# Waiting for the landing of each tile's row scatter before the next tile's is issued

## The chip, the cores and the metric

The kernel runs on one core of one Trainium2 chip. The metric is the device time of one execution in microseconds (us). Engines are named as the profile names them: PE (TensorE matmuls), PEld (TensorE weight loads), DVE (VectorE), ACT (ScalarE), POOL (GpSimd), SP (SyncE, which here only issues transfers). A name with a q (POOLq, ACTq, SPq) is an instruction of the engine's sequencer: a wait on semaphores, an increment, or the issue of a transfer.

## The reference, cut to what matters

Eight layers are applied to 4096 tokens (16 sequences of 256) of width 128. The second and the fourth are the same mixture of experts, and the change lies in them:

```python
x = x + attention(layernorm(x))              # 1
x = x + experts(layernorm(x))                # 2: below
x = x + gated_linear_recurrence(layernorm(x))# 3
x = x + experts(layernorm(x))                # 4: below, same weights
...                                          # 5 to 8: mamba, ffn, rope attention, ffn

def experts(x):                              # 4096 x 128
    probs = sigmoid(x @ router_w.T + expert_bias)        # 160 experts
    top_w, top_idx = top_k(probs, 8)
    top_w = 2.5 * top_w / (sum(top_w) + 1e-9)
    routed = sum over the 8 chosen e of top_w[e] * (silu(x @ w_gate[e].T) @ w_down[e].T)
    return routed + silu(x @ w_gate_shared.T) @ w_down_shared.T
```

## The kernel before, in words

The 4096 tokens are 32 tiles of 128 (`TILES`), in two halves of 16 tiles (`HALVES`, `HTILES`). The mixture runs twice (`run` 0 and 1). In each run and half, these stages follow one another:

1. Routing. PE, ACT and DVE make the router's probabilities, the eight choices and their weights (`route_half`), and then for each token and choice the row of a table in which it is to stand (`place`, `rows_of_slots`, which writes `SLOTS` at line 1985 and signals `s_idx`, four tiles at a time). The normalised tokens stand in `XNH` (signal `e_xn`).
2. Dispatch, on POOL (`dispatch`, lines 2022 to 2030). For each of the 16 tiles there are eight indirect transfers, one for each choice, each of which writes 128 rows of 512 bytes (64 KB) from `XNH` to `slot_rows[h]` in device memory. All eight of tile t raise the semaphore `d_rows[h][t % 4]` by 16 when they land; so four semaphores are used in turn, each four times in a half. POOL waits only for `e_xn` and `s_idx` before a tile, and `stand` (line 161) increments a semaphore that nobody waits for.
3. Experts (`experts_scalar`, `experts_tensor`, `experts_sync`, `results_out`). 72 groups of 4 tiles of the table: ACT's queue loads each group from `slot_rows[h]` (line 2078), PE transposes it (line 2207) and multiplies (lines 2246 and 2256), ACT and DVE empty the banks, ACT's queue stores to `slot_results[h]` (line 2094). SP brings in the experts' weights (lines 2119 and 2123). Ahead of the first load of a half, ACT waits in line 2097 until every dispatch transfer of that half has landed, since the table's rows are mixed from all tokens.
4. Gather, on POOL (`gather`, line 2040). The results' rows come back by indirect transfers, eight for each tile, and DVE adds them up with their weights (`sum_rows`, line 2010).

POOL has one order for all of it, in each run: dispatch of half 0, dispatch of half 1, gather of half 0, gather of half 1. ACT and PE run the experts of half 0 and then of half 1. So the dispatch of half 0 runs ahead of the experts, the dispatch of half 1 runs beside the experts of half 0, and the gather of half 0 beside the experts of half 1. In run 0 the routing of both halves comes ahead of the experts; in run 1 the routing, places and dispatch of half 0 are laid beside the recurrence layer, and those of half 1 come behind it.

Ahead of stage 3 stand these lines of `experts_scalar`:

```python
            for j in range(TPI):
                act.wait_ge(d_rows[h][j].sem, d_rows[h][j].end(run))
            for g in range(UNROLL):
                load(g)
```

and POOL's order is this one:

```python
            for run in range(2):
                for h in range(HALVES):
                    dispatch(pool, run, h)
                for h in range(HALVES):
                    gather(pool, run, h)
```

`at(run, i)` of a signal is the value that its semaphore has when step i of that run is complete; for `d_rows`, which counts 128 for a tile (8 transfers by 16) and starts from 0, it is 128 times the tiles so far.

Of the kernel before, what the change touches and what calls it, by code (L numbers as in the profile page):

```python
# [18 lines left out]
TPI = 4  # L19
# [34 lines left out]
def program(nc, a):  # L54
    ctx = ExitStack()
    with ctx:
# [5 lines left out]
        def signal(name, per=1, steps=STEPS, start=START):  # L62
            s = Signal(nc, ctx, name, per, steps, start)
            signals.append(s)
            return s
# [92 lines left out]
        def stand(eng):  # L158


            eng.sem_inc(stood, 1)
# [1537 lines left out]
        HTILES = TILES // HALVES  # L1699
# [106 lines left out]
        d_rows = [[signal(f"d_rows{h}{j}", 16 * TOPK, HSTEPS, start=0) for j in range(TPI)] for h in range(HALVES)]  # L1806
# [211 lines left out]
        def slots_of(t, k):  # L2018

            return SLOTS[:, t // TPI * TPI + TPI - 1 - t % TPI, k:k + 1]  # L2020

        def dispatch(pool, run, h):

            for t in range(HTILES * h, HTILES * h + HTILES):
                pool.wait_ge(e_xn.sem, e_xn.at(run, t // TPI))
                pool.wait_ge(s_idx.sem, s_idx.at(run, t // TPI))
                stand(pool)
                for k in range(TOPK):
                    pool.indirect_dma_start(out=slot_rows[h], out_offset=bass.IndirectOffsetOnAxis(ap=slots_of(t, k), axis=0),  # L2029
                                            in_=XNH[:, t], in_offset=None).then_inc(d_rows[h][t % TPI].sem, 16)  # L2030
# [318 lines left out]
        def middle_gpsimd(pool):  # L2349

            pool.wait_ge(cleared, 16 * HALVES)
# [5 lines that stand above are left out]
# [267 lines left out]
```

## Time and profile before

| | |
|---|---|
| median of 3 runs | 2437.4 us (2435.34 to 2440.62) |
| the profiled execution | 2440.62 us, its span from first to last instruction 2438.8 us |
| PE / PEld / DVE / ACT / POOL busy | 1592.2 / 1099.7 / 1357.6 / 961.1 / 1079.9 us |
| dispatch transfers (line 2029) | 512, in 4 stretches of 128 |
| gather transfers (line 2040) | 512, in 4 stretches of 128 |

The profile is of one execution, the slowest of the three. Shares of busy time are means over stages with different limits; what a wait costs is read from the chain of work that ended last, which is followed back from the last instruction, and from the instructions in order of time around it.

### The profile page before, as it was taken

The numbers are of one execution on the slowest core, as the hardware profiler recorded it, in microseconds if no ns is written. First come the engines' busy times: TensorE is split into PE (matmuls) and PEld (weight loads), VectorE is DVE, ScalarE is ACT, GpSimd is POOL, SyncE is SP. The second block draws the span as 40 slices with busy tenths as digits, with TensorE's granted clock in tenths as the row PEclk, the third lists the DMA queues.
The fourth block names the chain that finished last, engine by engine and source line by source line (L and its number), as shares of the span: only waits on it lengthen the run. The fifth ranks groups of instructions, "written<-read, shape, count | busy, mean of one in ns | idle before, by whom it ended". The sixth has DMA issues, their size and how long they took to land.

```text
span 2438.8 us, 40618 instructions
## 1 busy us (share of the span) xinstructions
PE 1592.2 (65%) x14020; PEld 1099.7 (45%) x14020; DVE 1357.6 (56%) x3644; ACT 961.1 (39%) x1757; POOL 1079.9 (44%) x1177
## 2 busy tenths in 40 slices
PE   3776342378788654455688788443435798888985
PEld 2554241256566444344466555321334345445544
DVE  3555883243255559668532355665347656666646
ACT  2663010134344431231243344369944334434334
POOL 2100277777477576677776577677012000000001
PEclk8997555689888865565798999766767679988997
DMA  7997111499999511211699999211000000000001
GB/s 226 245 368 283 36 50 52 157 316 364 317 359 342 199 53 48 69 50 51 227 361 341 319 357 362 89 51 49 1 0 0 1 1 2 1 1 2 1 1 35
DMA packets 276793, 352.97 MB, mean 145 GB/s; under 512 B 68624, under 2 KB 161104, under 8 KB 276432
## 3 DMA queue, kind: packets, MB, share of 16 engines
q10 hardware_dynamic: 83984, 153.13, 17.7%
q1 hardware_dynamic: 159840, 130.08, 17.4%
q0 software_dynamic: 32768, 67.17, 8.4%
q8 instruction: 114, 1.87, 0.3%
q14 instruction: 87, 0.71, 0.1%
HBM read 201.35 MB, written 167.51 MB: 151 GB/s over the span
## 4 chain that ended last, share of the span: by engine, by line
PE 37%; DVE 20%; ACT 13%; DMA 12%; issue 9%; POOL 6%; SPq 3%; ACTq 0%; DVEq 0%; POOLq 0%
DMA arena<-expert_blocks 11%; ACT arena L1144 6%; POOL slot_rows L2029 5%; PE psum L2256 4%; PE psum L2246 4%; PE psum L448 4%; PE psum L2207 3%; PE psum L1595 2%; SPq L2123 2%; PE psum L1576 2%; DVE X L2010 2%; PE psum L432 2%; PE psum L427 2%; ACT arena L1446 1%; PE psum L1592 1%
## 5 line engine op out<-in xcount | busy, mean ns | idle before, releaser
L2029 POOL DMA_INDIRECT slot_rows<-arena,SLOTS x512 | 512.8, 1002 | 277.9 <-issue 277.6
L2040 POOL DMA_INDIRECT arena<-slot_results,SLOTS x512 | 492.6, 962 | 246.8 <-issue 153.4
L1994 DVE COPY arena<-psum 128x512 f32<-128x512 f32 x288 | 197.1, 690 | 450.6 <-PE psum L2256 338.9
L2083 ACT ACTIVATE arena<-psum 128x512 f32<-128x512 f32 x288 | 172.1, 598 | 522.1 <-PE psum L2246 327.7
L169 POOL TENSOR_SCALAR rstd<-mv 128x4 f32<-128x4 f32 x32 | 6.8, 212 | 616.2 <-DVE mv L581 615.9
L2246 PE MATMUL psum<-arena 128*64 128x128 f32 x2304 | 206.7, 304 | 88.4 <-DMA arena<-expert_blocks 86.5
L2207 PE MATMUL psum<-ident,arena 128*128 128x128 f32 x1152 | 210.3, 311 | 82.5 <-DMA arena<-slot_rows 81.2
L2256 PE MATMUL psum<-arena 64*128 64x128 f32 x2304 | 224.0, 318 | 22.9 <-DVE arena L1994 22.9
L2256 PEld LDWEIGHTS psum<-arena 64*128 64x128 f32 x2304 | 166.0, 203 | 76.9 <-issue 73.0
L2246 PEld LDWEIGHTS psum<-arena 128*64 128x64 f32 x2304 | 131.5, 147 | 147.5 <-DMA arena<-expert_blocks 102.8
L2207 PEld LDWEIGHTS psum<-ident,arena 128*128 128x128 f32 x1152 | 135.4, 154 | 125.7 <-issue 71.1
L2010 DVE SCALAR_TENSOR_TENSOR X<-arena,WEIGHTS,X 128x128 f32<-128x128 f32 x512 | 179.7, 352 | 16.8 <-DMA arena<-slot_results,SLOTS 0.6
L1144 ACT ACTIVATE arena<-arena 128x1 f32<-128x1 f32 x510 | 150.0, 294 | 16.3
L1337 DVE TENSOR_REDUCE arena<-psum 128x1 f32<-128x128 f32 x256 | 74.1, 290 | 101.5 <-PE psum L1595 96.7
L606 PE MATMUL psum<-ident,XN 128*128 128x128 f32 x192 | 39.7, 343 | 139.1 <-DVE XN L594 121.6
L2090 ACT ACTIVATE arena<-psum 128x256 f32<-128x256 f32 x288 | 110.7, 384 | 42.7 <-PE psum L2256 30.7
L1446 ACT ACTIVATE arena<-psum 128x1536 f32<-128x1536 f32 x64 | 92.8, 1450 | 80.0 <-PE psum L432 80.0
L1338 DVE TENSOR_REDUCE arena<-psum 128x1 f32<-128x256 f32 x256 | 105.9, 414 | 0.0
L448 PE MATMUL psum<-arena 128*32 128x256 f32 (+1 forms) x1536 | 92.7, 347 | 8.6 <-ACT arena L1446 5.3
L606 PEld LDWEIGHTS psum<-ident,XN 128*128 128x128 f32 x192 | 27.8, 175 | 152.4 <-issue 78.6
L427 PE MATMUL psum<-arena 51*128 51x256 bf16 (+1 forms) x384 | 65.5, 289 | 40.9 <-ACT arena L349 23.2
L448 PE MATMUL psum<-arena,ones 128*32 128x256 f32 (+1 forms) x1536 | 88.7, 335 | 0.0
(253 smaller groups left out, 3048.9 us busy)
## 6 DMA issues: line engine op xcount, KB each, us to landing
arena<-slot_rows ACTq DMA_DIRECT2D x288, 256.0 KB
slot_results<-arena ACTq DMA_DIRECT2D x288, 256.0 KB
arena<-expert_blocks SPq DMA_DIRECT2D x512, 96.0 KB
slot_rows<-zeros SPq DMA_DIRECT2D x2, 18432.0 KB, 80.4
arena<-own_blocks SPq DMA_DIRECT2D x44, 256.0 KB
slot_rows<-arena,SLOTS POOLq DMA_INDIRECT x512, 2.2
arena<-slot_results,SLOTS POOLq DMA_INDIRECT x512
expert_blocks<-in_expert_w SPq DMA_DIRECT2D x1, 7680.0 KB, 25.9
```

Source lines behind the costliest of these rows:

```text
L427: pe.matmul(psum[:, bank, 0:256], kt[0:k, 0:128], qt[0:k, :], start=True, stop=False, skip_group_check=True)
L448: mm = pe.matmul(psum[32 * r:32 * r + 32, 3, 256 * half + lo:256 * half + hi], ones4[:, head_of(n, r) % 4, :] if half else vp(kt, head_of( ...
L1144: act.activation(H[:, g, t:t + 1], U[:, g, t:t + 1], ACT.Tanh, bias=H[:, g, t - 1:t]).then_inc(m_h[g], 1)
L1446: act.activation(PR2[:, g % 2], psum[:, 4:8, 0:384], ACT.Exp, scale=DH ** -0.5).then_inc(r_exp.sem, 1)
L1994: dve.tensor_copy(YSB[:, p].rearrange("p (c h) d -> p h c d", h=2), psum[:, first:first + 2, 0:256].rearrange("p h (c d) -> p h c d", c=2) ...
L2010: dve.scalar_tensor_tensor(X[:, t, :], GATHERED[:, j, k], WEIGHTS[:, t, k:k + 1], X[:, t, :], ALU.mult, ALU.add).then_inc(g_sum.sem, 1)
L2029: pool.indirect_dma_start(out=slot_rows[h], out_offset=bass.IndirectOffsetOnAxis(ap=slots_of(t, k), axis=0), in_=XNH[:, t], in_offset=None ...
L2040: pool.indirect_dma_start(out=GATHERED[:, n % TPI, k], out_offset=None, in_=slot_results[h], in_offset=bass.IndirectOffsetOnAxis(ap=slots_ ...
L2083: act.activation(XSBT[:, g % 2], psum[:, g % 2, :], ACT.Copy).then_inc(c_xt.sem, 1)
L2207: mm = pe.transpose(psum[:, p % 2, P * q:P * q + P], XSB[:, p, q], ident[:])
L2246: mm = pe.matmul(psum[lo:lo + INTER, 2 + 5 * (p % 2), o:o + P], gate_of(g, q), XSBT[:, p % 2, P * q:P * q + P], start=True, stop=True, ski ...
L2256: mm = pe.matmul(psum[:, 3 + 2 * (p % 2) + q % 2, c:c + P], HEB[lo:lo + INTER, p % 2, c:c + P], down_of(g, q), start=True, stop=True, skip ...
```

## The change

Before the transfers of each tile but the first of a half, POOL also waits until all eight transfers of the tile before have landed. There are 15 such waits in each of the four dispatches, 60 in all.

```diff
             for t in range(HTILES * h, HTILES * h + HTILES):
                 pool.wait_ge(e_xn.sem, e_xn.at(run, t // TPI))
                 pool.wait_ge(s_idx.sem, s_idx.at(run, t // TPI))
+                if t % HTILES:
+                    pool.wait_ge(d_rows[h][(t - 1) % TPI].sem, d_rows[h][(t - 1) % TPI].at(run, (t - 1) % HTILES // TPI))
                 stand(pool)
                 for k in range(TOPK):
                     pool.indirect_dma_start(out=slot_rows[h], out_offset=bass.IndirectOffsetOnAxis(ap=slots_of(t, k), axis=0),
```

## Rows read from the trace of the kernel before

**Rows 1.** The page: the chain that ended last, by line (share of span).

```profile
DMA arena<-expert_blocks 11%; ACT arena L1144 6%; POOL slot_rows L2029 5%; PE psum L2256 4%; PE psum L2246 4%; PE psum L448 4%; PE psum L2207 3%; PE psum L1595 2%; SPq L2123 2%; PE psum L1576 2%; DVE X L2010 2%; PE psum L432 2%; PE psum L427 2%; ACT arena L1446 1%; PE psum L1592 1%
```

**Rows 2.** By stretch: us; busy us (instructions) of PE, PEld, DVE, ACT, POOL; clock, DMA share, GB/s.

```profile
286.00:456.00 170.00, 47.09 (x207) 33.35 (x206) 89.23 (x287) 10.72 (x18) 130.34 (x129) 0.54 0.14 50
456.00:641.00 185.00, 149.28 (x1440) 109.97 (x1440) 69.08 (x117) 71.75 (x145) 126.28 (x128) 0.87 0.95 324
```

**Rows 3.** Chain in order of time, end of run 0's first dispatch: start, us, what.

```profile
449.07 0.96 POOL slot_rows L2029
450.05 0.04 POOLq L161
...
450.33 0.96 POOL slot_rows L2029
...
454.12 2.25 DMA slot_rows<-arena,SLOTS
...
456.47 2.73 DMA arena<-slot_rows
...
459.44 2.95 PE psum L2207 x12
```

**Rows 4.** Line 2029 in 286 to 456: its transfers from issue to landing.

```profile
DMA to landing us min/median/max: 2.2/2.2/3.4
```

**Rows 5.** Chain in order of time, where POOL leaves a wait for the indices.

```profile
285.41 0.20 DVE SLOTS L1985
...
285.64 0.04 POOLq L2026
...
285.73 0.04 POOLq L161
...
286.64 1.22 POOL slot_rows L2029
```

**Rows 6.** Instructions in order of time: half 1's last dispatch, first loads, first gather.

```profile
620.06 0.96 POOL L2029 DMA_INDIRECT slot_rows<-arena,SLOTS  x1 [0.30 <-issue]
641.26 3.04 ACTq L2078 DMA_DIRECT2D arena<-slot_rows  x4
646.08 0.98 POOL L2040 DMA_INDIRECT arena<-slot_results,SLOTS  x1 [25.06 <-DMA slot_results<-arena]
```

**Rows 7.** The same of run 1: first loads of either half.

```profile
1169.13 1.98 ACTq L2078 DMA_DIRECT2D arena<-slot_rows  x4
1354.77 2.82 ACTq L2078 DMA_DIRECT2D arena<-slot_rows  x4
```

**Rows 8.** Chain in order of time at run 1's first expert group.

```profile
1172.38 2.95 PE psum L2207 x12
```

**Rows 9.** POOL's queue q0, 456 to 641: packets, MB, share of 16 engines.

```profile
q0 software_dynamic: 4096, 8.40, 11.9%
```

**Rows 10.** POOL's queue q0 from 286 to 400, to 500 and to 610.

```profile
q0 software_dynamic: 2656, 5.44, 13.9%
...
q0 software_dynamic: 5086, 10.43, 13.9%
...
q0 software_dynamic: 7786, 15.97, 13.7%
```

**Rows 11.** Line 2029 in the same stretches: instructions, duration ns, first and last start.

```profile
L2029 POOL DMA_INDIRECT slot_rows<-arena,SLOTS x85: 954/958/2128, 286.6 to 399.8; - x85
...
L2029 POOL DMA_INDIRECT slot_rows<-arena,SLOTS x161: 954/958/2128, 286.6 to 499.0; - x161
...
L2029 POOL DMA_INDIRECT slot_rows<-arena,SLOTS x248: 954/958/2128, 286.6 to 610.0; - x124
```

**Rows 12.** Chain in order of time: first loads of half 1, in either run.

```profile
642.19 6.71 DMA arena<-slot_rows
...
1354.77 4.97 DMA arena<-slot_rows
```

## The prediction

> **What bounds the kernel now.** The page's chain comes first. In it the dispatch (line 2029) is 5% of the span, and most of the rest of the expert layers is the arrival of experts' weights [rows 1]. So POOL's issuing is on the path somewhere; the question is in which of the four dispatches. The stretches answer it [rows 2]. Run 0's half-0 dispatch has a stretch of 170 us of its own in which POOL issues 129 instructions (128 of the dispatch and one more) while DMA is at 0.14; in run 1 the same stretch ends with the first load at 1169.13 [rows 7]. The half-1 dispatch lies inside the experts of half 0, where DMA is at 0.95: transfers bound that stretch, and POOL's work is cover only.
>
> The chain at the end of run 0's first dispatch then shows the path to the us [rows 3]: POOL issues, the last transfer takes 2.25 us to land, at 456.37, ACT leaves its wait in line 2097 and issues the first load in 0.1 us, the load takes 2.73 us, PE starts at 459.44. Nothing there is slack: each us that this dispatch grows delays the experts by a us. Run 1 has nearly the same: first load at 1169.13 [rows 7], so its data are there at about 1169.13 + 2.97 = 1172.10 (2.97 is 459.44 - 456.47), and PE starts at 1172.38 [rows 8]. The slack is 0.3 us.
>
> For half 1 there is slack. Run 0's last dispatch instruction starts at 620.06 and lands a few us later, and the load that needs it goes out at 641.26 [rows 6]. From first load to first load the experts of half 0 take 641.26 - 456.47 = 184.8 us in run 0 and 1354.77 - 1169.13 = 185.6 us in run 1 [rows 3, 6, 7]. That is the cover that a slower half-1 dispatch has.
>
> **The change part by part.** It adds 60 waits and moves nothing. Behind the waiting instruction on POOL there are only the rest of the dispatches and then the gathers; who waits for those is ACT (first loads) and DVE (`sum_rows`).
>
> *One wait with DMA idle.* Now an instruction follows the one before by 0.96 + 0.30 = 1.26 us, across a tile's border too, since POOL's sequencer runs its increment in that gap [rows 3]. After the change the next start comes after the landing of the last transfer of the tile, 2.24 us after its start (median 2.2 in [rows 4], 2.25 for the one in [rows 3]), and after POOL has left its wait. What leaving a wait costs is shown where POOL waited for the indices: SLOTS ends at 285.61, the first transfer's instruction starts at 286.64, 1.03 us later, in which two POOLq instructions stand [rows 5]. With the third wait sharing the second POOLq instruction, only one of them lies behind the landing: 0.02 + 0.04 + 0.87 = 0.93, and I take 0.95. The lower bound is 0.30, the gap between two instructions that wait for nothing. So a border takes 2.24 + 0.95 = 3.19 us in place of 1.26: 1.93 more (1.28 with the lower bound). I use 1.91, since 0.93 + 2.24 - 1.26 = 1.91 is the sum of the rows alone.
>
> *Half 0's dispatch.* 15 borders x 1.91 = 28.7 us in run 0, all on the path. In run 1 the same less 0.3 of slack, 28.4. Sum 57.1.
>
> *Half 1's dispatch.* It starts right behind half 0's, 1.1 us before the first load (454.12 + 1.26 = 455.38 against 456.47 [rows 3]), and this stays so, since its first tile doesn't wait. But it runs beside the experts, and what a landing takes there no row gives outright; I bound it. Each transfer makes 32 records of q0. From 286 to 400 us, with DMA idle, 85 instructions were issued and 2656 records stood: 85 x 32 - 2656 = 64 open, 2.0 transfers, 2.5 us by 1.26. At 500 it is 161 x 32 - 5086 = 66, at 610 it is 248 x 32 - 7786 = 150 [rows 10, 11]. These are the first and the last of seven looks (500, 520, 540, 560, 580, 600, 610), with 66, 108, 126, 113, 69, 104 and 150 open: 105 in the mean, 3.3 transfers or 4.1 us, and at most 4.7 transfers or 5.9 us. The other view is the load of the table, 2.73 us on an idle chip and 6.71 and 4.97 where weights stream beside it [rows 3, 12]: 2.46 and 1.82 times, which on 2.24 is 5.5 and 4.1. A wait ends with the last of the 16 engines' parts, not with their mean, so I take 5.5, with 4.1 and 6.7 as ends (2.24, no effect of load, is a rival below).
>
> A tile then takes 7 x 1.263 (449.07 to 454.12 are four steps [rows 3]) + 5.5 + 0.95 = 15.3 us beside the experts and 8.84 + 2.24 + 0.95 = 12.0 once they have ended, against 10.1 now. When the experts of half 0 end, 184.8 + 1.1 = 185.9 us after its start, 185.9 / 15.3 = 12.15 tiles are out. The other 3.85 take 12.03 each, less 0.95 for the last, which nobody waits behind: 45.4 us. ACT waits that long in line 2097, where it now waits for nothing. In run 1, with 185.6 of cover, it is 44.8. Sum 90.2. Fewer q0 records beside the experts may end them earlier (q0 has 11.9% of the engines' time there, [rows 9], of which a quarter goes), but as the dispatch ends the stretch, each us saved gives back only 1 - 12.03/15.3 = 0.2 us: nothing.
>
> *Gathers.* The gather of half 0 starts at 646.08, released by the last store, 4.8 us after half 1's first load [rows 6]. After the change the stores have long landed, and it starts with that load or just before it. It is no later against the experts that cover it, so it costs nothing; without that cover it would cost those 5 us. PE may start colder after 45 us of standing still; DMA bounds what follows at 0.95, so I take nothing.
>
> Total: 57.1 + 90.2 = 147.3 us, made against the profiled execution, 2440.6 us (2438.8 of span and 1.8 around it): 2587.9. That execution is 3.2 above the median of the runs, so the forecast is 2437.4 + 147.3 = 2584.7, say 2585.
>
> The Trainium skill (DMA: Bandwidth & Descriptors, Anatomy of one DMA) puts a transfer issued by POOL at about 2.0 us and its bytes by 436 GB/s, 2.15 us for 64 KB, as an estimate: the idle rows agree (2.24). Taken as fixed, it would leave half 1's landings at that too, and is the first rival. The same page (Queues, rings and completion order) says that each DMA engine takes packets from its queues by turns; by that a transfer beside two streaming queues waits its turn at each, which is what the records left open show.
>
> **The rivals.**
>
> *Landings don't grow under load.* For it: at 500 us no more is open than on the idle chip, 66 against 64. Against it: 105 in the mean of the seven looks. Half 1's dispatch would take 12.0 a tile: 16 x 12.03 - 0.95 - 1.1 = 190.5 from the first load, against 184.8 and 185.6: 5.7 and 4.9 us. Total 57.1 + 10.6 = 68, time 2505.
>
> *They grow to the mean only,* 4.1: 13.9 a tile, 13.4 tiles under cover, 30.4 and 29.8 us left; total 117, time 2555. At the other end, 6.7, it is 16.5 a tile, 56 and 55 us, total 168, time 2606.
>
> *Leaving the wait costs only 0.30.* For it: POOL's sequencer runs ahead. Against it: [rows 5], where it had been idle as it will be here. 15 x 1.28 = 19.2 and 18.9; half 1: 14.6 a tile, 12.7 out, 3.3 x 11.4 - 0.3 = 37 twice. Total 112, time 2549.
>
> *Faster, or no change.* POOL's fewer transfers beside the experts leave their DMA more room: at most 11.9% of 184.8 us, 22 us a run, 44 in all [rows 9]. This decides if half 0's 57 us and half 1's delay fall below it, that is, if a border costs under 44 / 30 = 1.5 us and half 1 stays covered; and the 1.28 of the cheap wait would then give 2440.6 - 44 + 38 = 2435, against a median of 2437, faster by 0.2%. It needs three quarters more relief than the change makes, and 2.24 us landings under load. The same sign would come if the value waited for were reached early (a tile's semaphore is waited for at 128 times its count, which is complete landing, so it isn't).
>
> **How the numbers follow.** The main case, landings of 4.8 to 6.2 us and a full wake-up, 0.60. Mean landings 0.13; beyond 6.2, 0.08; cheap wake-up 0.09; no growth 0.07; faster 0.02, no change 0.01. The range takes in the cheap wake-up (2549), the mean landings (2555) and the upper end (2606) with some room: 2530 to 2618. The main case alone is 2568 to 2600. 0.2% (5 us) is about what a measurement of this kernel can tell from no change; faster 0.02, same 0.01, slower 0.97.
>
> **What would show it.** Line 2029's start to start across a tile's border at about 3.2 us in half 0 and 6.4 in half 1; both half-0 stretches near 199 us; a wait of ACT and PE for POOL's last landing, some 45 us, between the halves' experts, with DMA nearly idle; POOL's busy time unchanged near 1080 us; what follows run 0's experts later by 74 us, and what follows run 1's by 147. I would be wrong if the second pause were absent or under 30 us (landings shorter under load), or if the borders of half 0 took under 2.8 us (wake-up).

## The result, and the profile after

The changed kernel takes 2576.7 us (median of 4 runs, 2570.8 to 2576.98) against 2439.01 us of the kernel before (4 runs, 2435.34 to 2443.06). The ratio is 1.0559, with a 95% interval of 1.0535 to 1.0582: slower by 137.7 us. The forecast was 2585 us, 147.3 us more, with a range of 2530 to 2618. The profiled execution took 2582.0 us, somewhat more than each of the four; its span is 2580.2 us, 141.4 us more than before (2438.8).

The page's chain of the work that ended last, by line; the dispatch is line 2031 now, and all lines behind it are 2 higher:

```profile
POOL slot_rows L2031 14%; DMA slot_rows<-arena,SLOTS 7%; ACT arena L1144 5%; DMA arena<-expert_blocks 5%; PE psum L448 4%; PE psum L1595 2%; PE psum L2258 2%; PE psum L2248 2%; PE psum L1576 2%; DVE X L2010 2%; PE psum L432 2%; PE psum L2209 2%; PE psum L427 1%; ACT arena L1446 1%; SPq L2125 1%
```

The dispatch has gone from 5% to 14%, and the landings of its transfers, which were not among the lines named, to 7%. The weights' arrival has shrunk from 11% to 5% [rows 1]. It still bounds the experts of half 0, but the chain no longer runs through it there, since they now end long before the dispatch of half 1. POOL's waits, by what ended them (us in all, times, longest):

```profile
POOL slot_rows L2031 <- DMA slot_rows<-arena,SLOTS: 194.3, 58, 6.3
```

58 of the 60 waits are put down to a transfer's landing; they hold 194 us, of which 58 x 0.30 = 17 would be there as plain gaps. Not all of the rest is lost: a part lies under the cover of half 1.

The stretches (us; busy us and instructions of PE, PEld, DVE, ACT, POOL; clock, DMA share, GB/s): run 0's first dispatch, the experts of half 0, the pause, and the pause of run 1:

```profile
288.00:487.00 199.00, 47.38 (x205) 33.92 (x205) 89.28 (x287) 10.71 (x18) 129.45 (x129) 0.53 0.12 42
487.00:671.50 184.50, 148.69 (x1440) 109.55 (x1440) 69.09 (x117) 71.50 (x145) 99.08 (x101) 0.89 0.93 315
671.50:714.40 42.90, 0.00 (x0) 0.00 (x0) 0.00 (x0) 0.00 (x0) 26.14 (x28) 0.51 0.26 88
1445.00:1496.00 51.00, 2.71 (x38) 2.06 (x36) 2.67 (x4) 0.77 (x2) 31.62 (x34) 0.55 0.31 98
```

Against [rows 2] the first stretch has the same 129 instructions and the same busy time of POOL (129.45 against 130.34) in 199 us in place of 170. The experts of half 0 take as long as before, 184.5 us, though POOL issues 101 transfers beside them in place of 128. Then comes a stretch that did not exist: nothing but POOL works, the remaining 26 instructions of the dispatch go out (the count of 28 has one that began before and the first of the gather), and DMA is at 0.26. The gather starts at 713.26, 1.1 us ahead of half 1's first load, as forecast.

One border in half 0, in the chain in order of time (start, us, what):

```profile
459.26 2.22 DMA slot_rows<-arena,SLOTS
461.49 0.02 issue
461.51 0.02 POOLq L2028
461.53 0.04 issue
461.57 0.04 POOLq L161
461.62 0.74 issue
462.35 0.96 POOL slot_rows L2031
```

From 459.26 to 462.35 are 3.09 us, where the step was 1.26 [rows 3]: 2.22 of landing and 0.87 from the landing to the next start. In the second half's dispatch, beside the experts, a border is twice that (instructions in order of time; in brackets the idle time before and what ended it):

```profile
566.36 0.96 POOL L2031 DMA_INDIRECT slot_rows<-arena,SLOTS  x1 [0.30 <-issue]
573.21 0.96 POOL L2031 DMA_INDIRECT slot_rows<-arena,SLOTS  x1 [5.89 <-DMA slot_rows<-arena,SLOTS]
```

6.85 us from start to start, so 5.98 of landing by the same 0.87. And this is how the pause ends, in the chain in order of time:

```profile
712.01 2.21 DMA slot_rows<-arena,SLOTS
714.22 0.02 issue
714.24 0.04 ACTq L2099
...
714.40 2.70 DMA arena<-slot_rows
...
717.14 2.98 PE psum L2209 x12
```

ACT leaves its wait in line 2099 at the landing, 43 us after the last store of half 0. The load in this chain then takes 2.70 us; before, the one in the chain took 6.71 beside weights and stores [rows 12].

The first loads of the two halves, run 0 and then run 1 (instructions in order of time):

```profile
487.00 1.32 ACTq L2080 DMA_DIRECT2D arena<-slot_rows  x3
...
714.40 0.81 ACTq L2080 DMA_DIRECT2D arena<-slot_rows  x2
...
1265.65 1.78 ACTq L2080 DMA_DIRECT2D arena<-slot_rows  x4
...
1494.68 1.29 ACTq L2080 DMA_DIRECT2D arena<-slot_rows  x3
```

From these and those of before [rows 6, 7], with the first dispatch instruction of each run (286.64 and 999.63 before, 288.25 and 1066.02 after) and the start of the last store of half 1 (822.3 and 1534.0 before, 889.9 and 1672.7 after), the 141.4 us come apart:

| stretch | before, us | after, us | more | forecast |
|---|---|---|---|---|
| run 0: first dispatch to first load | 169.8 | 198.8 | 28.9 | 28.7 |
| run 0: first load of half 0 to that of half 1 | 184.8 | 227.4 | 42.6 | 45.4 |
| run 0: first load of half 1 to its last store | 181.0 | 175.5 | -5.5 | 0 |
| run 1: first dispatch to first load | 169.5 | 199.6 | 30.1 | 28.4 |
| run 1: first load of half 0 to that of half 1 | 185.6 | 229.0 | 43.4 | 44.8 |
| run 1: first load of half 1 to its last store | 179.2 | 178.0 | -1.2 | 0 |
| all else | 1368.8 | 1372.0 | 3.1 | 0 |

### The profile page after: what moved, and what is told of

Read it like the earlier page. It is cut to its first block, busy times and chain, and to the rows that moved or that the text cites. A ratio compares the mean times of both kernels' runs of the same rounds, so it can differ in the third digit from the quotient of the medians.

```text
span 2580.2 us, 40678 instructions
## 1 busy us (share of the span) xinstructions
PE 1596.3 (62%) x14020; PEld 1100.8 (43%) x14020; DVE 1357.6 (53%) x3644; ACT 960.1 (37%) x1757; POOL 1075.6 (42%) x1177
## 3 DMA queue, kind: packets, MB, share of 16 engines
q1 hardware_dynamic: 159840, 130.08, 16.6%
## 4 chain that ended last, share of the span: by engine, by line
PE 29%; DVE 16%; POOL 14%; DMA 13%; issue 12%; ACT 12%; SPq 2%; ACTq 0%; POOLq 0%; DVEq 0%
POOL slot_rows L2031 14%; DMA slot_rows<-arena,SLOTS 7%; ACT arena L1144 5%; DMA arena<-expert_blocks 5%; PE psum L448 4%; PE psum L1595 2%; PE psum L2258 2%; PE psum L2248 2%; PE psum L1576 2%; DVE X L2010 2%; PE psum L432 2%; PE psum L2209 2%; PE psum L427 1%; ACT arena L1446 1%; SPq L2125 1%
## 5 line engine op out<-in xcount | busy, mean ns | idle before, releaser
L2209 PE MATMUL psum<-ident,arena 128*128 128x128 f32 x1152 | 210.0, 311 | 229.9 <-DMA arena<-slot_rows 229.0
```

Of the source, the lines that this page charges most:

```text
L2209: mm = pe.transpose(psum[:, p % 2, P * q:P * q + P], XSB[:, p, q], ident[:])
```

## The experiments

Twelve kernels. In the diffs the kernel with all waits is the one changed, unless said otherwise. Ratios are to runs of the kernel before on the same chip.

**Waits in half 0 only.**

```diff
-                if t % HTILES:
+                if t % HTILES and h == 0:
```

> The 15 waits stand in half 0's dispatches only. My theory: half 0's dispatch is on the path in both runs of the mixture, half 1's without waits has 18 us of cover, so only the two first stretches grow: first dispatch to first load by 28.9 us in run 0 and 30.1 in run 1 as in the changed kernel, and no pause between the halves' experts. Sum +59 us, time near 2498, ratio 1.024. Rival A, the whole extra time comes from the waits that lie beside the streaming weights: under +15 us. Rival B, a later half 0 also eats the cover of half 1: +59 and a pause of several us in each run, over +70.

Measured: ratio 1.0238 (1.0209 to 1.0268), 2503.4 against 2442.3 us. First dispatch to first load grows by 29.1 and 29.8 us in its profile, and there is no pause. Half 1's last dispatch and first load, instructions in order of time:

```profile
650.04 0.96 POOL L2031 DMA_INDIRECT slot_rows<-arena,SLOTS  x1 [0.30 <-issue]
...
673.65 2.29 ACTq L2080 DMA_DIRECT2D arena<-slot_rows  x2
```

The load goes out 23.6 us after the last instruction of the dispatch (21.2 before, [rows 6]): the cover of half 1 is intact. Rivals A and B are out: the time grew by 61 us, and there is no pause.

**Waits in half 1 only.**

```diff
-                if t % HTILES:
+                if t % HTILES and h == 1:
```

> The 15 waits stand in half 1's dispatches only. My theory: half 1's dispatch outgrows the experts of half 0 by what the changed kernel shows, 42.6 and 43.4 us, and what follows the pause gives back some 6.7 us (experts of half 1 were 5.5 and 1.2 us shorter there). Sum +79 to +86 us, time 2518 to 2525, ratio 1.032 to 1.035, and with the half-0 kernel it adds up to the whole change (+138). Rival, the two parts are not additive since the same cover is used twice: the sum of the two kernels' extra times differs from 138 by over 15 us.

Measured: ratio 1.0352 (1.0314 to 1.0391), 2525.6 against 2442.3 us. From first load to first load the profile has 225.7 and 229.4 us, 40.9 and 43.7 more than before. The two parts together make 0.059, the whole change 0.0559; the difference of 0.0031 (8 us) lies inside the intervals. The parts add up.

**The same waits, one tile later.**

```diff
-                if t % HTILES:
-                    pool.wait_ge(d_rows[h][(t - 1) % TPI].sem, d_rows[h][(t - 1) % TPI].at(run, (t - 1) % HTILES // TPI))
+                if t % HTILES >= 2:
+                    pool.wait_ge(d_rows[h][(t - 2) % TPI].sem, d_rows[h][(t - 2) % TPI].at(run, (t - 2) % HTILES // TPI))
```

> Before tile t POOL waits for tile t-2 instead of t-1, in 56 places. The landing waited for is then over 8 x 1.26 = 10.1 us old, and the longest landing seen is 6.8 us. My theory: the cost of a border is landing plus leaving the wait, and both vanish if the value is already there when the sequencer comes to it: 0 us, ratio 1.000 within 0.2%, border 1.26 us. Rival, any wait in front of an indirect transfer stops POOL and costs the 0.9 us of leaving it: 28 borders in half 0 x 0.86 = +24 us, half 1 hidden, ratio 1.010.

Measured: ratio 0.9993 (0.9977 to 1.0008). A wait whose value is already there costs nothing: the 28 waits of half 0 are on the path, where the rival's 0.86 us each would have made 24 us (those of half 1 are covered and tell nothing). The waits put down to landings in the first dispatch are its plain gaps of 0.30:

```profile
  DMA slot_rows<-arena,SLOTS: 3.0, 10
```

**Waits at the first four borders of half 1.**

```diff
-                if t % HTILES:
+                if h == 1 and 1 <= t % HTILES <= 4:
```

> Waits only at tiles 1 to 4 of half 1, beside the experts' beginning. My theory: landings there are 2.9 to 4.7 us, so four borders add about 4 x (3.7 + 0.86 - 1.26) = 13 us to a dispatch that has 17.8 (run 0) and about 18 us (run 1) until the load that needs it: all of it is covered, 0 us, ratio 1.000 within 0.2%. Rival, waiting beside the experts costs wherever it stands, since POOL's transfers or the experts' are disturbed: +26 us in both runs, ratio 1.011.

Measured: ratio 1.0004 (0.9988 to 1.0019). The dispatch does end later, and nobody notices (instructions in order of time):

```profile
630.77 0.95 POOL L2031 DMA_INDIRECT slot_rows<-arena,SLOTS  x1 [0.30 <-issue]
...
641.67 2.99 ACTq L2080 DMA_DIRECT2D arena<-slot_rows  x4
```

The last instruction moved from 620.06 to 630.77, the load from 641.26 to 641.67 [rows 6]: 10.7 us of waiting were hidden.

**Waits at the first eight borders of half 1.**

```diff
-                if t % HTILES:
+                if h == 1 and 1 <= t % HTILES <= 8:
```

> Waits at tiles 1 to 8 of half 1 only. The first eight borders there took 3.73 to 7.26 us in the changed kernel, together 45.3 us in run 0 and 43.3 in run 1, in place of 8 x 1.26: +35.2 and +33.2. My theory: the first 17.8 and 18 us of that are cover, the rest is a pause between the halves' experts: +17.4 and +15.2, less up to 5 us that the experts of half 1 give back after a pause: +28 to +33 us, time 2468 to 2473, ratio 1.011 to 1.014. Rival, there is no cover and the four-wait kernel stood still for another reason: +68 us, ratio 1.028.

Measured: ratio 1.0099 (1.0065 to 1.0133), 2466.0 against 2438.6 us: 27.4 us, at the lower edge of the 28 to 33 expected, and far from the rival's 68. The loads of half 1 stand at

```profile
656.73 1.29 ACTq L2080 DMA_DIRECT2D arena<-slot_rows  x3
...
1381.59 1.78 ACTq L2080 DMA_DIRECT2D arena<-slot_rows  x4
```

so the pauses are 656.73 - 641.26 = 15.5 us in run 0 (17.4 expected), and 16.6 in run 1 (15.2 expected; its first load of half 0 is at 1179.32). The experts of half 1 were 5.3 and 4.6 us shorter. With four borders nothing, with eight 16 us, with fifteen 43: the waits cost what is over the cover.

**A load beside the first dispatch, without waits.** It is an added transfer and changes no result: the tables of results are cleared ahead of their first use. Against the kernel before:

```diff
                 else:
                     more_weights(n - OWN_GROUPS, p)
+                if hr == 0 and m == UNROLL - 1:
+                    for results in slot_results:
+                        sp.dma_start(results.rearrange("(p r) d -> p (r d)", p=P).rearrange("p (n z) -> p n z", z=512),
+                                     zeros[:].unsqueeze(1).broadcast_to([P, SLOT_TILES * D // 512, 512])).then_inc(blocked, 16)
...
+            if hr == 0:
+                act.wait_ge(blocked, 16 * 9)
             for j in range(TPI):
                 act.wait_ge(d_rows[h][j].sem, d_rows[h][j].end(run))
```

> The kernel before with a load added beside run 0's first dispatch: behind the first four groups of weights SP clears both tables of results (37 MB of zeros, which the kernel overwrites later), and ACT waits for that ahead of the experts. No waits between tiles. Both theories: POOL's step stays 1.26 us and the dispatch 167.5 us from first to last start, since nothing waits for a landing; the first load goes out when dispatch and fill are both done, near 456 to 465.

Measured: ratio 1.0003 (0.9990 to 1.0016). First to last start 167.5 us, first load at 457.35. The landings did grow, from 2.2 us [rows 4], though nothing waits for them (line 2029 from 300 to 380 us, where DMA is at 1.02):

```profile
DMA to landing us min/median/max: 6.5/6.6/7.3
```

**The same load with the waits in half 0.**

> The same load with the waits in half 0. My theory: the price of a border follows the load on DMA, not the half: while the fill runs (some 150 us) landings take 4 to 6 us in place of 2.2, a tile 14 to 15.5 us in place of 12, and run 0's first dispatch takes 25 to 40 us more than the 196.5 us from first to last start that it takes with waits and no load; run 1's, which has no load beside it, stays at 197 to 199 us. Rival, the long landings of half 1 come from the experts' loads of the same table rows or from POOL's own backlog: then the fill changes nothing, 196 to 200 us.

Measured: ratio 1.0370 (1.0344 to 1.0396; two runs only), against 1.0238 without the load. Two steps of the first dispatch, in order of time, and the view of line 2031 from 288 to 380 us:

```profile
299.16 0.96 POOL L2031 DMA_INDIRECT slot_rows<-arena,SLOTS  x1 [0.30 <-issue]
306.53 0.96 POOL L2031 DMA_INDIRECT slot_rows<-arena,SLOTS  x1 [6.41 <-DMA slot_rows<-arena,SLOTS]
```

```profile
DMA to landing us min/median/max: 6.5/6.6/7.9
```

While the fill keeps DMA at 0.94 and more, to about 400 us, a landing takes 6.6 us in place of 2.2 [rows 4], and a border 7.3 to 8.0 in place of 3.1; behind it the borders are 3.1 again. The landing came out longer than the 4 to 6 us expected and the fill shorter than the 150. First to last start is 221.3 us, 24.7 more than the 196.5 with waits and no load, just under the 25 to 40 expected, while run 1's dispatch takes 198.0. The rival (the fill changes nothing) is out. Without waits the same load cost the dispatch nothing. So the price of waiting for a landing follows the traffic, and POOL doesn't feel the longer landings as long as it doesn't wait for them.

**Waiting for the seventh transfer, and for the sixth.** Half 0 only. One transfer of each tile raises a semaphore of its own. As no semaphore was left, the one of the first clearing was merged with that of the weights' copies. PICK is 6 and 5:

```diff
-                if t % HTILES:
-                    pool.wait_ge(d_rows[h][(t - 1) % TPI].sem, d_rows[h][(t - 1) % TPI].at(run, (t - 1) % HTILES // TPI))
+                if t % HTILES and h == 0:
+                    pool.wait_ge(d_one.sem, d_one.at(run, (t - 1) % HTILES))
                 stand(pool)
                 for k in range(TOPK):
                     pool.indirect_dma_start(out=slot_rows[h], out_offset=bass.IndirectOffsetOnAxis(ap=slots_of(t, k), axis=0),
-                                            in_=XNH[:, t], in_offset=None).then_inc(d_rows[h][t % TPI].sem, 16)
+                                            in_=XNH[:, t], in_offset=None).then_inc((d_one if h == 0 and k == PICK else d_rows[h][t % TPI]).sem, 16)
```

> Half 0 only. The seventh of each tile's eight transfers gets a semaphore of its own, and the next tile waits for that one alone; it lands 2.23 us after its start, so 0.97 us after the start of the eighth, a hundredth after the eighth's instruction ends. My theory has two prices, the landing and the leaving of a wait (0.86 from landing to next start, as in the changed kernel): border 0.97 + 0.86 = 1.83 in place of 1.26, 15 x 0.57 = 8.6 us a run, +17 us in all, ratio 1.007. Rival, leaving a wait costs only the 0.30 of any gap and the rest belongs to the landing: border 1.27, 0 us, ratio 1.000.

> The same with the sixth transfer, which lands 0.29 us before the eighth starts, so before POOL's sequencer comes to the wait. My theory: nothing, ratio 1.000 within 0.2%, border 1.26. Rival, a wait on a transfer's semaphore costs POOL something by standing there: 30 borders x 0.57 = +17 us as with the seventh.

Measured, seventh: ratio 1.0079 (1.0056 to 1.0103). The chain in order of time at one border; the seventh starts at 452.31, the eighth at 453.57, the next tile at 455.40:

```profile
452.31 2.22 DMA slot_rows<-arena,SLOTS
...
454.56 0.02 POOLq L2030
...
454.62 0.04 POOLq L161
454.67 0.74 issue
455.40 0.96 POOL slot_rows L2033
```

1.83 us from the eighth's start, as expected. The landing comes as the eighth's instruction ends, and there are still 0.87 us to pay. Sixth: ratio 1.0017 (1.0005 to 1.0028). The borders are 1.26 in the profile, so the waits themselves cost nothing there; the 4 us of the ratio are not explained. The merged semaphore is hardly the cause, since the last kernel below has it too and measured 0.9997.

**Two waits a tile.** To the waits in half 0, one in the middle of the tile:

```diff
                 for k in range(TOPK):
+                    if k == TOPK // 2 and h == 0:
+                        pool.wait_ge(d_rows[h][t % TPI].sem, d_rows[h][t % TPI].at(run, t % HTILES // TPI, 16 * k))
                     pool.indirect_dma_start(out=slot_rows[h], out_offset=bass.IndirectOffsetOnAxis(ap=slots_of(t, k), axis=0),
```

> Half 0 only, with a second wait in the middle of each tile, for the landing of its first four transfers: 31 waits in each dispatch in place of 15. My theory: every wait costs the same, 28.8 / 15 = 1.92 us, and all of half 0 is on the path: 31 x 1.92 = 59.5 us a run, +119 us, time 2559, ratio 1.049, or 61 us above the kernel with the waits in half 0 once a tile. Rival, what costs is the draining of a tile's eight transfers in flight, and a wait for four is cheaper: under +95 us.

Measured: ratio 1.0426 (1.0374 to 1.0479), 105 us; neither the 119 of my theory nor clearly under the rival's 95. In the profile the two dispatches of half 0 take 216.7 and 216.4 us from first to last start, 98.5 more in all than before (167.5 and 167.1). So a wait in the middle is cheaper than one at a border, and the part of my theory by which all waits cost the same fell. A middle wait and a border, one behind the other in the chain in order of time:

```profile
443.67 2.24 DMA slot_rows<-arena,SLOTS
445.91 0.27 issue
446.17 0.96 POOL slot_rows L2033
...
449.96 2.25 DMA slot_rows<-arena,SLOTS
...
452.23 0.02 POOLq L2028
...
452.29 0.04 POOLq L161
452.34 0.74 issue
453.08 0.96 POOL slot_rows L2033
```

The landing is the same. But in the middle the next transfer starts 0.27 us after it, at the border 0.87. The two prices make 15 x 1.83 + 16 x 1.24 = 47.3 us a run, against 49.2 and 49.3 in the profile. At the border two sequencer instructions stand between; in the middle there is none, the transfer carries the wait itself. Either this or the number of transfers in flight (four or eight) could be the reason, and two more kernels tell them apart.

**The wait behind the increment.** All 60 waits, each in another order:

```diff
-                if t % HTILES:
-                    pool.wait_ge(d_rows[h][(t - 1) % TPI].sem, d_rows[h][(t - 1) % TPI].at(run, (t - 1) % HTILES // TPI))
                 stand(pool)
+                if t % HTILES:
+                    pool.wait_ge(d_rows[h][(t - 1) % TPI].sem, d_rows[h][(t - 1) % TPI].at(run, (t - 1) % HTILES // TPI))
                 for k in range(TOPK):
```

> The changed kernel with all 60 waits, but each written behind the sequencer's increment (stand) instead of ahead of it, so that the tile's first transfer carries the wait itself, as the mid-tile waits of the kernel with two waits a tile did (2.50 us from start to start). Theory now: the 0.86 us of leaving a wait is the price of a sequencer instruction that stands between landing and transfer; carried by the transfer it is 0.27. Half 0: border 2.51, 15 x 1.25 = 18.8 us a run in place of 28.9. Half 1: each border 0.6 shorter, pause about 34 us in place of 42.6. Sum 2 x 18.8 + 2 x 34 less 6 given back = +100 us, ratio 1.041. Rival, a POOL that stood still for 2 us needs 0.86 to start again whatever carries the wait, and the mid-tile waits were cheap for another reason (four in flight, not eight): nothing changes, +138 us, ratio 1.056.

Measured: ratio 1.0409 (1.0375 to 1.0443), where the changed kernel has 1.0559. One border of half 0, instructions in order of time:

```profile
461.73 0.96 POOL L2031 DMA_INDIRECT slot_rows<-arena,SLOTS  x1 [0.30 <-issue]
464.23 0.96 POOL L2031 DMA_INDIRECT slot_rows<-arena,SLOTS  x1 [1.54 <-DMA slot_rows<-arena,SLOTS]
```

2.50 us with eight in flight, so the number in flight is not the reason, and the rival (1.056) is out. The same border in the chain in order of time (the landing is 2.23 us after the start at 461.73, at 463.96):

```profile
464.00 0.04 POOLq L161
464.05 0.18 issue
464.23 0.96 POOL slot_rows L2031
```

The increment (line 161) is recorded between the landing and the transfer here too, and yet it is 0.27 us. So an instruction in between is not what costs, against the wording of the expectation; what has gone is the sequencer instruction that held the wait. All 60 waits of this kernel leave 0.27 us after the landing, and nearly all of the changed kernel's 0.87. Why a wait held so costs 0.60 us more no run here shows, nor what it would cost with no increment behind it.

From first load to first load it is 222.2 and 224.0 us, 37 and 38 more than before, where 34 was expected, and the first dispatches are 18.1 and 21.7 us longer (18.8 expected). A quarter of the change's cost (1.0409 against 1.0559) was not the landing, but where the wait was written.

**The seventh's landing, with the wait behind the increment.** Against the kernel that waits for the seventh:

```diff
-                if t % HTILES and h == 0:
-                    pool.wait_ge(d_one.sem, d_one.at(run, (t - 1) % HTILES))
                 stand(pool)
+                if t % HTILES and h == 0:
+                    pool.wait_ge(d_one.sem, d_one.at(run, (t - 1) % HTILES))
```

> Half 0 only, waiting for the seventh transfer's landing (0.97 us after the eighth's start) as before, but with the wait behind the increment. Theory now: 0.97 + 0.27 = 1.24, less than the 1.26 of a step: no cost, ratio 1.000 within 0.2%, where the same wait ahead of the increment gave borders of 1.83 us. Rival as above: border 1.83, +17 us, ratio 1.007.

Measured: ratio 0.9997 (0.9981 to 1.0013). The border, instructions in order of time, is an ordinary step of 1.26 us:

```profile
443.68 0.96 POOL L2033 DMA_INDIRECT slot_rows<-arena,SLOTS  x1 [0.30 <-issue]
444.94 0.96 POOL L2033 DMA_INDIRECT slot_rows<-arena,SLOTS  x1 [0.30 <-DMA slot_rows<-arena,SLOTS]
```

## Why the prediction was right, and where it was off

**Which dispatch is on the path.** Right. Half 0's is, us for us: +28.9 and +30.1 in the changed kernel (28.7 and 28.4 forecast), ratio 1.0238 alone. Half 1's has its cover: four borders stay under it, eight run over it by 16 us.

**The border with DMA idle.** Forecast 3.17 us, measured 3.09: landing 2.22 and 0.87 for leaving the wait. The 0.93 read from POOL's wait for the indices [rows 5] was a good price, but not for the reason given. The prediction put one POOLq instruction behind the landing and 0.87 us behind that; there are two (lines 2028 and 161), and 0.74 us behind them. That the two differences nearly cancel was luck. And not any POOL that has stood idle pays 0.87, but one whose wait is held by a sequencer instruction; carried by the transfer it is 0.27. Most borders are 3.09 or 3.10; a few longer ones (up to 3.87 in run 0 and 4.59 in run 1) and some longer steps in run 1 made up for the cheaper price, so that the dispatches still grew by 28.9 and 30.1 us. So the rival of the cheap wake-up (0.30, total 112 us) was the right price for another way of writing the same change, which measured 1.0409, some 100 us.

**The landing beside the experts.** Forecast 5.5 us in every tile. In run 0 the fifteen borders of half 1 are 3.73, 4.48, 4.36, 5.55, then eight from 4.80 to 7.26, then 4.44, 3.09 and 3.10. Less 0.87 the middle eight have landings of 5.6 us in the mean, so the size under full load was right. (No landing beside the experts is recorded by itself; these are borders less 0.87.) The pauses came out at 42.6 and 43.4 us where 45.4 and 44.8 were forecast, and that so little is missing is partly luck, as two errors stand against each other. The first four landings have 3.7 us in the mean, in a stretch (487 to 542) where DMA is at 0.84 and not yet at the 0.98 that follows; with them the fifteen borders make 80.5 us, where the forecast's terms make 87.5. And the steps inside the tiles make 145.6 us in place of 112 x 1.263 = 141.5, since some of them last 1.6 to 2.8 us. The trace of before had that already: 164.7 us from first to last start of half 1's dispatch, 1.30 a step. The fill kernels show that traffic sets the landing: 6.6 us with none of the experts' transfers in sight. The estimate came from records left open and from the slower table loads [rows 10 to 12]; the upper reading, which was taken because a wait ends with the last part, was the nearer one. The Trainium skill (DMA: Bandwidth & Descriptors, Anatomy of one DMA) has 2.0 us and the bytes at 436 GB/s; the idle landings agree, 2.22, and the loaded ones don't, 5.6 and 6.6. The same page (Latency and other measured facts) says that device memory's access latency rises with load and that a lighter load makes the fixed cost smaller; the direction agrees. That a transfer waits its turn behind each other queue, as the prediction puts it from that page, no run here shows by itself: beside the fill, which is one queue (q1 has 92% of the engines' time there), a landing is longer than beside the experts' two.

**After a pause.** Forecast nothing, measured -5.5 and -1.2 us. This term of the sum was missed, and it is the largest single one between the 147.3 us of the forecast and the 141.4 of the profiled execution; the median, 137.7, lies another 3.7 lower. The prediction noted that the loads of half 1 took 6.71 and 4.97 us beside the end of half 0's traffic [rows 12], used it as a measure of load, and didn't carry it on: once the pause has let the traffic drain, the experts of half 1 get going sooner. PE's first matmul comes 2.7 us after the first load in both runs, where it came 5.4 and 5.0 after it. The first 15 us from the first load (us; busy us and instructions of PE, PEld, DVE, ACT, POOL; clock, DMA share, GB/s), before in run 0 and 1, then after:

```profile
641.26:656.26 15.00, 8.43 (x58) 6.01 (x60) 0.57 (x1) 3.57 (x8) 7.74 (x9) 0.66 0.89 294
1354.77:1369.77 15.00, 9.26 (x76) 6.54 (x76) 1.11 (x2) 4.88 (x10) 7.84 (x9) 0.77 0.93 304
...
714.40:729.40 15.00, 12.26 (x98) 9.07 (x100) 2.00 (x3) 5.77 (x12) 11.34 (x12) 0.71 0.76 233
1494.68:1509.68 15.00, 11.87 (x92) 8.75 (x92) 1.38 (x2) 5.23 (x11) 11.33 (x12) 0.66 0.76 217
```

PE is 40 and 16 matmuls ahead by then (98 against 58, 92 against 76), which at the 8.3 a us that follow is 4.8 and 1.9 us. The other kernels say the same, and that run 1's 1.2 us is small because the execution before was a quick one. From first load to the start of the last store, half 1 takes 173.6 to 178.1 us in run 0 and 174.6 to 178.0 in run 1 in the four kernels with a pause (means 175.7 and 176.4), and 176.8 to 182.5 and 179.2 to 186.5 in the ten without (means 179.4 and 182.0).

**Fewer POOL transfers beside the experts give nothing back.** Right as far as it can be seen: 184.5 us with 101 of them, 184.8 with 128, in a stretch that differs by several us between kernels whose code is the same there (run 0: 181.3 to 188.9). A relief of 22 us, as the rival with the other sign needed, is out.

**All else.** The +3.1 us outside the mixture is of the size by which spans of one kernel differ, and no experiment touches it.

## What to carry to other kernels

A wait for a transfer's landing put between back-to-back issues costs landing + restart - step each time, if the issuing engine is on the path; ask first what covers it, and price the landing at the traffic that runs beside it, not at the idle chip. A wait that is met before the sequencer reaches it costs nothing, so if order is needed wait for an older transfer (here two tiles back; or the seventh of eight, if the transfer carries the wait). Where a wait must block, let it be the last thing ahead of the instruction it protects: in this kernel an increment written behind it turned 0.27 us into 0.87.

## What the runs showed of the hardware that was not expected

- POOL's indirect transfer starts 0.27 us after the landing if it carries the wait, 0.87 us if the wait stands in a sequencer instruction with an increment behind it; of these 0.74 us lie between the last sequencer instruction and the transfer.
- One 64 KB scatter lands in 2.22 us on idle DMA, in 5.6 us beside the experts (mean of eight borders less 0.87) and in 6.6 us (median, 6.5 to 7.9) beside a 37 MB fill. If nothing waits, POOL's step of 1.26 us stays as it is in all three: a whole dispatch takes 167.5 us from first to last start with DMA idle and beside the fill, and 164.7 beside the experts.
- After a pause of 15 to 46 us between the halves' experts PE's first matmul came 2.6 to 2.8 us after the first load, in all four kernels that have one; without a pause it came 4.7 to 6.6 us after it.
